# A decoder layer: another order of the first batch and the rounds, and a last stage with weight halves on GpSimd and gelus first

### What does this kernel compute?

```python
x = _layernorm(x + attn(x, Wq, Wk, Wv, Wo))        # 16 heads, A = (q k^T)^2 * causal, o = A v / (A.sum + eps)
x = _layernorm(x + xattn(x, ctx, ctx, WK, WV, WQ)) # causal softmax(Q K^T / 16) V
x = _layernorm(x + ffn(x))                         # top-1 of 8 experts
# ffn:
gates = softmax((x @ w_red) @ wg_n.T); idx = argmax(gates)
h = gelu(x @ W1[idx] + b1[idx])                    # 256 -> 512
o = (h @ W2[idx] + b2[idx]) * max(gates)           # 512 -> 256
```

### What was edited?

In the first batch x is loaded ahead of Wq; VectorE splits the value weights (xv) before it goes on with the gate's norm, and TensorE forms the first context product before the gate product; VectorE splits the last two experts of W1 before the third sums instead of before the fourth, and copies these sums before the second context values. In the rounds the first transpose of heads comes two calls later on TensorE, and the value product of two tiles is cut in two, with scores between. In the last stage GpSimd forms the low halves of three experts of W2 and VectorE those of five, at other places; VectorE copies the second columns earlier; ScalarE runs the first two gelus ahead of the gates' Exp, with a small Exp behind them; TensorE forms the first two up products with their biases before the logits, and the fourth tile's up product before the first down product; the banks of `hidden_T` change places.

```diff
@@ -68,6 +68,7 @@
     LINKS = 44
+    ON_POOL = 3
     TAIL = 3
@@ -285,8 +286,8 @@
+            sp.dma_start(x_in, tokens(x, 0)).then_inc(x_loaded, 16)
             sp.dma_start(wq_raw, chunked(Wq)).then_inc(q_loaded, 16)
-            sp.dma_start(x_in, tokens(x, 0)).then_inc(x_loaded, 16)
             sp.dma_start(wk_raw, chunked(Wk)).then_inc(k_loaded, 16)
@@ -468,6 +469,11 @@
             power(2 * ROUNDS)
+            pool.wait_ge(x1_ready, 4 * B)
+            for e in range(ON_POOL):
+                pool.wait_ge(w2_rounded, e + 1)
+                nc.gpsimd.tensor_tensor(w2_lo[:, e], w2_lo[:, e].bitcast(F32), w2_hi[:, e].bitcast(F32),
+                                        ALU.subtract).then_inc(w2_halved, 1)
             power(2 * ROUNDS + 1)
@@ -598,7 +604,7 @@
                 act.wait_ge(hT_full, i * XG + c + 1)
-                nc.scalar.activation(hT[c % 2][0], banks[4 + c % 2][:].rearrange("p (k t) -> p k t", k=HK),
+                nc.scalar.activation(hT[c % 2][0], banks[5 - c % 2][:].rearrange("p (k t) -> p k t", k=HK),
                                      ACT.Copy).then_inc(hT_rounded, 1)
@@ -609,10 +615,11 @@
             tile_T(0, 1)
+            gelu(0, 0)
+            gelu(0, 1)
+            nc.scalar.activation(copied_once[:], of_parity[:, 0:1], ACT.Exp)
             tile_T(0, 2)
             gates(ROUNDS)
-            gelu(0, 0)
-            gelu(0, 1)
             def step(i, c, left=SORTED):
@@ -704,7 +711,7 @@
-            def to_rows(w, srcT, tiles=range(TT)):
+            def to_rows(w, srcT, tiles=range(TT), bank=None):
@@ -714,7 +721,7 @@
                         last.then_inc(g_full, 1)
-                return job
+                return bank
@@ -739,7 +746,7 @@
                 pe.wait_ge(gate_loaded, 32)
-                pe.wait_ge(w_ready, 4)
+                pe.wait_ge(w_ready, 5)
                 bank, job = g_slot()
@@ -910,7 +917,7 @@
                 for k in range(HK):
-                    last = nc.tensor.transpose(banks[4 + c % 2][:, k * P:(k + 1) * P], act_h[c % 2][:, k * P:(k + 1) * P], ident[:])
+                    last = nc.tensor.transpose(banks[5 - c % 2][:, k * P:(k + 1) * P], act_h[c % 2][:, k * P:(k + 1) * P], ident[:])
                 last.then_inc(hT_full, 1)
@@ -965,10 +972,10 @@
             scores(3)
+            wait_emptied(context_done)
+            to_columns(w_in["xqk"], ctxT, [0])
             wait_emptied(gate_done)
             gate_done = gate_product()
-            wait_emptied(context_done)
-            to_columns(w_in["xqk"], ctxT, [0])
             wait_emptied(gate_done)
@@ -1027,13 +1034,14 @@
                 scores(5)
-                heads_T(i + 1, 0)
                 attend(i + 1, 1)
                 scores(6)
+                heads_T(i + 1, 0)
                 rows_T(i, 0)
                 rows_done = rows_T(i, 1)
-                to_rows(w_in["xv"], ctxT, [0, 1])
+                bank = to_rows(w_in["xv"], ctxT, [0])
                 scores(7)
+                to_rows(w_in["xv"], ctxT, [1], bank)
                 heads_T(i + 1, 1)
@@ -1083,27 +1091,27 @@
             rows_done = rows_T(ROUNDS, 1)
-            up_products(0, 1, known)
-            bank = logits(rows_done)
             pe.wait_ge(ones_ready, 1)
...
             up(0, 0, known, (2,), products=False)
+            up_products(0, 1, known)
             up(0, 1, known, (3,), products=False)
+            bank = logits(rows_done)
             logits_T(ROUNDS, bank)
             tile_T(0, 2)
+            hidden_T(0, 0)
             rank(ROUNDS, bank)
-            pe.wait_ge(g_empty, g.value(g.at))
-            hidden_T(0, 0)
             tile_T(0, 3)
             up(0, 2, known, (4,))
+            pe.wait_ge(g_empty, g.value(g.at))
             hidden_T(0, 1)
+            tile_T(0, 4)
+            up(0, 3, known)
             pe.wait_ge(experts_known, 1)
...
             down(0, 0, known)
-            tile_T(0, 4)
-            up(0, 3, known)
             hidden_T(0, 2)
@@ -1411,6 +1419,11 @@
                 nc.vector.memset(place[:, 0:1], 0.0).then_inc(ordered, 1)
+
+            def hidden_T(i, c):
+                dve.wait_ge(hT_rounded, i * XG + c + 1)
+                nc.vector.tensor_tensor(hT[c % 2][1], banks[5 - c % 2][:].rearrange("p (k t) -> p k t", k=HK),
+                                        hT[c % 2][0].bitcast(F32), ALU.subtract).then_inc(hT_ready, 1)
@@ -1439,17 +1452,17 @@
             nc.vector.reduce_sum(wg_norm[:, 0:1], wg_sq, AX.X).then_inc(norm_sq, 1)
+            dve.wait_ge(xv_loaded, 16)
+            halved([w[:] for w in w_in["xv"]], xv_raw).then_inc(w_ready, 1)
             dve.wait_ge(norm_ready, 1)
...
             weights_product()
-            dve.wait_ge(xv_loaded, 16)
-            halved([w[:] for w in w_in["xv"]], xv_raw).then_inc(w_ready, 1)
             halved_columns(CK)
             gate_T()
+            copied(qpT, [0])
             gate_product()
-            copied(qpT, [0])
             dve.wait_ge(bias_loaded, 32)
@@ -1460,12 +1473,12 @@
             heads_T(1)
-            context_v(1)
-            attend(0, 2)
-            heads_T(2)
             dve.wait_ge(w1_loaded, 16)
...
                 halved((w1_hi[:, e], w1_lo[:, e]), w1_lo[:, e].bitcast(F32)).then_inc(w1_halved, 1)
+            attend(0, 2)
+            context_v(1)
+            heads_T(2)
             attend(0, 3)
@@ -1538,18 +1551,16 @@
             order_pages()
+            columns(1)
             cross_scores([1])
-            columns(1)
-            low_halves([0])
             cross_scores([2])
             probs_T(0)
-            low_halves([1])
             cross_scores([3])
...
             variance(0)
-            low_halves([2, 3])
+            low_halves([3, 4])
             dve.wait_ge(rows_stored, ROUNDS * (16 * TT) + 16)
@@ -1558,13 +1569,14 @@
             columns(1)
-            low_halves([4, 5])
+            low_halves([5, 6])
             gate_copy(ROUNDS)
...
             slots(ROUNDS)
-            low_halves([6])
+            tile_T(0, 3)
+            hidden_T(0, 0)
             bookkeeping(more=False)
@@ -1576,11 +1588,6 @@
                 dve.wait_ge(dve_step, written)
-
-            def hidden_T(i, c):
-                dve.wait_ge(hT_rounded, i * XG + c + 1)
-                nc.vector.tensor_tensor(hT[c % 2][1], banks[4 + c % 2][:].rearrange("p (k t) -> p k t", k=HK),
-                                        hT[c % 2][0].bitcast(F32), ALU.subtract).then_inc(hT_ready, 1)
@@ -1611,8 +1618,6 @@
             low_halves([7])
-            hidden_T(0, 0)
-            tile_T(0, 3)
             hidden_T(0, 1)
...
             tile_T(0, 4)
```

### Where does the old version spend its time?

The page is one execution under the profiler, slowest core; times in us unless marked ns, Lnnn a source line. Parts: engine busy times, 40 slices in busy tenths (PEclk is TensorE's granted clock), DMA queues, the critical chain, the costliest instruction groups (busy, mean ns, idle before and its releaser), DMA issues.

```text
span 373.6 us, 8102 instructions
## 1 busy us (share of the span) xinstructions
PE 340.9 (91%) x2649; PEld 254.4 (68%) x2650; DVE 247.2 (66%) x736; ACT 149.1 (40%) x184; POOL 126.8 (34%) x185
## 2 busy tenths in 40 slices
PE   6999987999999999999999999968869999999980
PEld 5765646777456786566776565766658899899970
DVE  3573337777648679547679566889985576766781
ACT  2253541254465244546144556253052343333420
POOL 2054320212336521334630333820124334343443
PEclk9998998999999999999999999999989999999996
DMA  7973901101000311000110000770202222212000
GB/s 244 362 285 109 264 5 56 58 8 51 2 3 1 112 56 56 0 0 0 57 56 0 0 0 0 259 249 14 62 16 74 71 72 68 71 56 78 20 22 0
DMA packets 22938, 27.23 MB, mean 73 GB/s; under 512 B 1953, under 2 KB 19772, under 8 KB 22917
## 3 DMA queue, kind: packets, MB, share of 16 engines
q1 hardware_dynamic: 20996, 22.60, 19.3%
q0 software_dynamic: 1920, 4.35, 3.3%
HBM read 19.64 MB, written 8.22 MB: 75 GB/s over the span
## 4 chain that ended last, share of the span: by engine, by line
PE 78%; DVE 12%; issue 3%; ACT 2%; DMA 1%; POOL 1%; SPq 0%; DVEq 0%; ACTq 0%; POOLq 0%
PE bank L692 20%; PE s_banks L764 11%; PE bank L781 10%; PE s_banks L897 8%; PE bank L925 8%; PE s_banks L811 4%; PE bank L836 4%; PE bank L669 3%; PE bank L913 2%; PE bank L684 2%; PE bank L790 2%; ACT at_space L519 2%; PE s_banks L907 1%; DMA work<-in_x 1%; DVE at_space L1300 1%
## 5 line engine op out<-in xcount | busy, mean ns | idle before, releaser
L519 ACT ACTIVATE at_space<-s_banks 128x2048 f32<-128x2048 f32 x40 | 75.2, 1880 | 85.9 <-PE s_banks L764 85.9
L385 POOL TENSOR_SCALAR_AFFINE_SELECT at_space<-at_space 128x512 f32<-128x512 f32 (+1 forms) x56 | 38.5, 703 | 112.0 <-ACT at_space L519 112.0
L764 PE MATMUL s_banks<-work 32*128 32x128 f32 (+3 forms) x512 | 46.2, 464 | 2.9 <-ACT at_space L519 2.9
L482 POOL DMA_INDIRECT out<-tok,put x23 | 23.6, 1026 | 44.8 <-DVE tok L1600 43.9
L781 PE MATMUL bank<-at_space,work 128*32 128x128 f32 (+3 forms) x512 | 37.8, 436 | 0.0
L764 PEld LDWEIGHTS s_banks<-work 32*128 32x128 f32 x512 | 22.6, 186 | 18.7 <-ACT at_space L519 7.3
L396 POOL TENSOR_TENSOR rstd<-ve,half 128x2 f32<-128x2 f32 x16 | 12.9, 805 | 46.1 <-DVE ve L1239 46.1
L781 PEld LDWEIGHTS bank<-at_space,work 128*32 128x32 f32 x512 | 14.5, 109 | 20.2 <-issue 17.7
L596 ACT ACTIVATE tok<-s_banks 128x512 f32<-128x512 f32 x23 | 13.7, 598 | 28.1 <-PE s_banks L907 28.1
L448 POOL DMA_INDIRECT x_rows<-xr,slot_i x16 | 16.7, 1044 | 14.9 <-DVE slot_i L1360 10.7
L897 PE MATMUL s_banks<-w_hi,w_xqk_hi 128*128 x46 | 20.5, 446 | 0.3 <-DVE w_xqk_lo L1306 0.3
(11 more groups left out here) (248 smaller groups left out, 833.3 us busy)
## 6 DMA issues: line engine op xcount, KB each, us to landing
work<-in_x SPq DMA_DIRECT2D x8, 512.0 KB, 3.4
w_lo<-in_L_ffn_W SPq DMA_DIRECT2D x1, 4096.0 KB, 17.3
at_space<-in_L_ffn_W SPq DMA_DIRECT2D x4, 1024.0 KB, 10.5
at_space<-x_rows SPq DMA_DIRECT2D x23, 129.0 KB, 2.0
x_rows<-xr SPq DMA_DIRECT2D x1, 2838.0 KB, 12.7
work<-in_ctx SPq DMA_DIRECT2D x4, 512.0 KB, 3.5
out<-tok,put POOLq DMA_INDIRECT x23, 2.5
at_space<-in_L_attn_Wq SPq DMA_DIRECT2D x1, 256.0 KB, 2.8
```

The costliest lines, as they stand in the source:

```text
L385: ins = nc.gpsimd.affine_select(out=diag, in_=diag, compare_op=ALU.is_ge, fill=zero, base=0, pattern=[[0, diag.shape[1]], [1, P]], channel ...
L482: nc.gpsimd.indirect_dma_start(out=out_rows, out_offset=bass.IndirectOffsetOnAxis(ap=put[:, buf:buf + 1].bitcast(U32), axis=0), in_=res[bu ...
L519: nc.scalar.activation(at[:, unit % 5 * STRIPS:(unit % 5 + 1) * STRIPS, :], s_space[:], ACT.Square, scale=float(F) ** -0.5).then_inc(s_tak ...
L764: last = nc.tensor.matmul(s_bank[a][:, col:col + L - j * P], k_all[rows, chunk, j * P:(j + 1) * P], q_of[parity][rows, chunk, j * P:L], st ...
```

### What were the times without the change?

| | before |
|---|---|
| median of three runs | 373.56 us |
| the profiled execution | 375.45 us, span 373.6 us |
| TensorE (PE) busy | 340.9 us, 91% |
| VectorE (DVE) busy | 247.2 us, 66% |
| ScalarE (ACT) busy | 149.1 us, 40% |
| GpSimd (POOL) busy | 126.8 us, 34% |
| share of the chain that ended last | PE 78%, DVE 12%, issue 3%, ACT 2% |
| mean granted TensorE clock | 0.978 of full speed |

### What did the forecast say?

TensorE was taken to bound the rounds, with gains where it waits for VectorE in the first batch and last stage: 373.6 - 5.4 - 0.3 - 3.7 = 364.2 us, range 361 to 368.5 us.

### What happened to the run time?

Slower: a run takes 0.57% more time than it did.

The changed kernel takes 375.3 us (median of 16 runs, 374.23 to 377.93) against 373.36 us before (median of 16 runs beside them). The ratio is 1.0057 with a 95% interval of 1.0037 to 1.0077: slower by about 0.6%, where 2.5% faster was forecast. The profiled execution took 375.8 us, with a span of 374.1 us.

What follows compares the result with a forecast made beforehand.

Steps and rivals of the forecast that it cites:

- The first batch: Start of the kernel: earlier x load and context product, W1 split in an earlier VectorE gap, earlier third-sums copy; together about 5.4 us.
- the load of x: First batch: x, the second load, starting at 1.30 us, should land about 0.5 us sooner as first.
- The rounds: Rounds, TensorE over 90% busy: new order of transposes and value products worth perhaps 0.1 us a round, 0.3 us in all.
- The last stage: Last stage: W2 halves 2.3 us, earlier columns 0.7 us, filled idle time 1.2 us, less 0.5 us set aside; 3.7 us.
- earlier columns: Last stage: VectorE's earlier copy of columns gives 0.7 us.
- The term that failed: Last stage: 0.5 us set aside for two more ScalarE table loads and for VectorE being slowed beside GpSimd.
- the 2.3 us for the moved subtractions: Last stage: two W2 halves of 1.13 us on the chain leave VectorE, as GpSimd makes three of eight; 2.3 us gained.
- The prediction's contrary way: GpSimd's halves slow VectorE's softmax chain, table loads delay routing, or early splits delay first sums; about 375 us; slower 0.04.
- The fourth tile's product ahead of the first down product fills idle time: Last stage, 270 to 280 us: with gelus first and this order, about 1.2 us of TensorE's idle time is filled.
- The table loads: Last stage: two more ScalarE loads, within the 0.5 us set aside; feared to hold up the gates' exponentials, then the routing.

### Why was the prediction wrong?

The forecast was 364.2 us, from 361 to 368.5 us; 375.3 us was measured, outside the range and on the other side of 373.4 us.

**The first batch: right.** The prediction took 5.4 us from loading x first, the earlier context product, and the split of W1's last experts in an earlier gap. With the new start and rounds alone the kernel took 366.5 us, 7.0 us under before; 1.4 us of it come from the rounds, so about 5.6 us from the first batch. The context product started at 27.02 us instead of 29.41 us and took 1.67 us instead of 2.68 us. From TensorE's first 36 products to its products behind the last heads (54.42 us after, 60.41 us before) it took 51.3 us in both traces with the old start and 46.0 us with the new one, 5.3 us less, where 4.9 us was forecast for all but the load of x. The 0.5 us for the load of x can't be told: the first of these 36 products started at 7.80 and 9.16 us with x second and at 7.55 to 8.47 us with x first. The two traces showed 8.8 us at the start of the last stage, 1.8 us more than the medians, as the profiled execution of before was 2.1 us over its median; the first softmax started at 80.66 us in it, and at 77.90 us in another kernel with the same start.

**The rounds: right in direction, too small in size.** The term of 0.1 us a round measured 0.45 us: 57.98 us instead of 58.43 us from one round's first exponential to the next.

**The last stage: wrong, and this step failed.** GpSimd takes over three of the eight subtractions that form the low halves of W2. The prediction took 2.3 us for the two of them that lay on the chain, 1.13 us each on VectorE, 1.9 us for earlier columns and filled idle time of TensorE, and set aside 0.5 us for table loads and for VectorE being slowed beside GpSimd. A gain of 3.7 us was expected; measured was a loss of 8.8 us (375.3 us against 366.5 us with the new start alone). The term that failed is the 0.5 us: it priced VectorE as slowed, and VectorE was stopped. The main cause is that GpSimd's three subtractions, 6.95 us from 239.61 us on, stopped three small VectorE instructions that read two tensors from SBUF. The chain of the changed kernel shows them:

```profile
240.50 1.49 DVE place L1410
241.99 0.02 issue
242.01 2.27 DVE place L1411
244.28 0.02 issue
244.31 2.27 DVE place L1412
...
247.49 2.92 PE s_banks L818 x4
```

Each has one element per partition and needs about 0.2 us. They ended at 241.98, 244.27 and 246.57 us, 2.3 us apart. That is the length of one GpSimd subtraction (a third of 6.95 us is 2.32 us), and the last of GpSimd's three ended at 246.56 us: each of the three steps ended as one of GpSimd's did. The columns that TensorE waited for stood behind them. TensorE did nothing for 5.87 us, its granted clock fell to the lower level of 1.2 GHz (0.50 of full speed from 247.40 to 250.30 us), and its next two score products took 2.92 and 3.03 us instead of 1.56 and 1.88 us. TensorE's order of time, before and after:

```profile
251.60 1.56 PE L811 MATMUL s_banks<-batch_space 128*128 128x384 f32 x4 [1.17 <-DVE batch_space L1252]
...
253.32 1.88 PE L811 MATMUL s_banks<-batch_space 128*128 128x512 f32 x4
```

```profile
247.49 2.92 PE L818 MATMUL s_banks<-batch_space 128*128 128x384 f32 x4 [5.87 <-DVE batch_space L1260]
...
250.85 3.03 PE L818 MATMUL s_banks<-batch_space 128*128 128x512 f32 x4
```

With the page ordering moved ahead of GpSimd's work, and all of that work kept, the kernel took 367.5 us, 7.8 us less; with the eight subtractions back on VectorE it took 367.9 us, 7.4 us less. These two times differ by 0.4 us, within their noise, so the 2.3 us for the moved subtractions were not gained either.

The Trainium skill, in "SBUF — State Buffer", section "SBUF: two separate sides", says that VectorE and GpSimd share a pair of ports by an exclusive lock, held for a whole instruction, and that a VectorE instruction with two SBUF inputs takes part in it against a GpSimd instruction that reads SBUF. The trace agrees: the steps with two SBUF inputs took 1.56, 2.26 and 2.26 us, and the additions with one input in PSUM 0.30 us beside the same GpSimd work.

The trace of before held a sign of this that was read past. GpSimd's small power step took 1.60 us beside VectorE's subtraction of two SBUF tensors and 0.69 us elsewhere:

```profile
260.66 2.35 DVE L1300 TENSOR_TENSOR at_space<-at_space,work 128x1024 fp32r<-128x1024 f32 x2
260.83 1.60 POOL L396 TENSOR_TENSOR rstd<-ve,half 128x2 f32<-128x2 f32 x1 [14.55 <-DVE ve L1239]
...
266.07 0.69 POOL L396 TENSOR_TENSOR rstd<-ve,half 128x2 f32<-128x2 f32 x1 [3.64 <-DVE ve L1239]
```

In both directions the instruction that started second took longer. The prediction's contrary way named GpSimd and a time of 375 us, which is what came, but it named the softmax steps, which were not slowed, and was given a chance of 4 in 100. A price from the durations of the instructions alone could not find it; the question to ask was which VectorE instructions with two SBUF inputs run inside GpSimd's 7 us.

**"The fourth tile's product ahead of the first down product fills idle time": the same order brought a wait.** The prediction left out that the first up product with its bias now stands ahead of the logits, and that the bias transfer is issued only at 264.21 us, as SyncE starts it behind VectorE's last variance, which the change left as it was:

```profile
264.21 3.37 DMA batch_space<-bias_rows
267.58 0.99 issue
268.58 0.49 PE s_banks L914
```

TensorE waited 1.90 us for it, its clock fell again, and the logits, on which the routing of all later pages hangs, started at 271.89 us, 7.3 us after the first up product instead of 3.5 us before the change. With only the second up product and the logits put back ahead of the bias the kernel took 373.7 us, 1.6 us less. With this and the early page ordering it took 364.4 us, 3.1 us less than with the early ordering alone, 10.9 us less than the changed kernel and 2.1 us less than with the new start alone. What filling the idle time brought by itself (1.2 us was forecast) was not measured.

**The table loads: not the loss.** Around the gates there are three of them instead of one, 1.28 us each, and all three stayed in that kernel of 364.4 us; what they cost alone was not measured. That this time is near the forecast of 364.2 us is chance: the start and the rounds brought 7.0 us instead of 5.7 us, and the repaired last stage 2.1 us instead of 3.7 us. In its trace the routing's slots come 39.3 us after VectorE makes `two_rows` at the start of the last stage, against 39.7 us with the last stage of before, and TensorE then waits 1.58 us for the first page that needs them, which lands 12.3 us behind the slots.

### What carries over to other kernels?

Before elementwise work is moved to GpSimd, list the VectorE instructions that will run beside it and read two tensors from SBUF: each, however small, can cost as much as what is left of GpSimd's current instruction, and in a chain of small ones each cost one GpSimd instruction here (2.26 us for 0.2 us of work). Put such steps ahead of GpSimd's work, or see whether one operand can be in PSUM (such additions took 0.30 us here beside GpSimd). When the order of TensorE's work is changed, look not only at what each product needs but at what waits for the products behind a new wait: here a bias of 32 KB held up the logits, and these every later page.

### What did the runs show of the hardware that was not expected?

- VectorE got exactly one small instruction in between two of GpSimd's: the second and the third stopped step took 2.26 us each, the length of one of GpSimd's three (6.95 us together). So VectorE was let through at the end of each GpSimd instruction, and not only at the end of the three.
- It works both ways: GpSimd's power step on two numbers per partition took 1.53 to 1.60 us beside VectorE's subtractions and 0.69 to 0.87 us without them, in all eight traces.
- A wait of 2.0 to 2.8 us of TensorE for a fetched page was followed by products at the lower clock that cost 1.3 to 1.6 us more, in two kernels; behind a wait of 1.76 us and one of 1.58 us the products ran at full clock.
- Two executions of the same code differed by 2.8 us at the first softmax (80.66 and 77.90 us): 1.4 us at TensorE's first 36 products, the rest in products at half the clock at about 60 us, which only one of the two had. A difference of two traces is good to a few us only, and the timed medians are needed beside it.
